# A third buffer of one-hot keys in the first layer of a two-layer graph network

## The diff under test

There are three buffers of one-hots, used in turn. Comparison n waits until the counts of sub-step n - 3 are built. Two comparisons stand ahead of the loop, and in the loop comparison n + 2 stands ahead of the other work of sub-step n. The space of the one-hots grows by half.

```diff
-    LAG, TURNED = 2, 10
+    LAG, TURNED, HOT_RING = 2, 10, 3
...
-        KEYS, HOTS = NW * HALVES, 2 * GW * 128 * HALVES
+        KEYS, HOTS = NW * HALVES, HOT_RING * GW * 128 * HALVES
...
-        all_hots = window_space[:, 2 * KEYS:2 * KEYS + 2 * HOTS].rearrange("p (q i w k h) -> p q i w k h", q=2, i=2, w=GW, k=128)
+        all_hots = window_space[:, 2 * KEYS:2 * KEYS + 2 * HOTS].rearrange("p (q i w k h) -> p q i w k h", q=HOT_RING, i=2, w=GW, k=128)
...
-                    ge(dve, s_built, n - 1)
+                    ge(dve, s_built, n - HOT_RING + 1)
                     full = [128, 2 * GW, 128, HALVES]
-                    V.tensor_tensor(all_hots[:, n % 2].rearrange("p i w k h -> p (i w) k h"),
+                    V.tensor_tensor(all_hots[:, n % HOT_RING].rearrange("p i w k h -> p (i w) k h"),
...
-                onehots(0)
+                for n in range(HOT_RING - 1):
+                    onehots(n)
                 for t in range(T + LAG):
                     for g in range(NG):
-                        onehots(NG * t + g + 1)
+                        onehots(NG * t + g + HOT_RING - 1)
...
-                            ins = M.matmul(BP[:, w * 128 + FIRST[h]:w * 128 + P], col_hot[:, n % 2, w, :, h],
-                                           row_hot[:, n % 2, w, FIRST[h]:P, h], start=(h == 0), stop=(h == HALVES - 1))
+                            ins = M.matmul(BP[:, w * 128 + FIRST[h]:w * 128 + P], col_hot[:, n % HOT_RING, w, :, h],
+                                           row_hot[:, n % HOT_RING, w, FIRST[h]:P, h], start=(h == 0), stop=(h == HALVES - 1))
```

## The computation

```python
def _L0_gnn_ref(x, src, dst, W_in, b_in, W_out, b_out, W_root, b_root):     # SAGE, both directions
    x_in = mean over edges into a node of x[src]   @ W_in.T + b_in
    x_out = mean over edges out of a node of x[dst] @ W_out.T + b_out
    return 0.5 * x_out + 0.5 * x_in + x @ W_root.T + b_root

def _L1_gnn_ref(x, src, dst, W, att_src, att_dst, bias):                    # attention
    h = x @ W
    e = leaky_relu((h @ att_src)[src] + (h @ att_dst)[dst], 0.2)
    alpha = exp(e - seg_max(e)[dst]) / sum of the same over the edges into dst
    return segment_sum(h[src] * alpha[:, None], dst) + bias

x = layernorm(x + _L0_gnn_ref(x, ...))
x = layernorm(x + _L1_gnn_ref(x, ...))
```

## Where the time went without the edit

| what | value |
|---|---|
| time, median of 3 runs | 527.46 us (526.98 to 530.27) |
| the profiled execution, its own time | 528.43 us |
| its span | 526.5 us |
| TensorE (PE) busy in the span | 470.2 us, 89% |
| VectorE (DVE) busy in the span | 457.2 us, 87% |
| ScalarE (ACT) busy in the span | 228.8 us, 43% |
| one degree addition, line 915 | 0.481 us, 120 of them |
| one eviction of counts, line 644 | 0.707 us, 125 of them |

### One profiled run, no edit

How to read it: one execution, slowest core, us unless ns; L and a number is a source line. 1 busy time by engine, 2 the same in 40 slices (tenths; PEclk the granted TensorE clock), 3 DMA queues, 4 the chain that set the end, 5 groups by cost and what they waited for, 6 DMA issues and landing times. The chain is left out here.

```text
span 526.5 us, 12537 instructions
## 1 busy us (share of the span) xinstructions
PE 470.2 (89%) x5277; PEld 400.4 (76%) x5277; DVE 457.2 (87%) x798; ACT 228.8 (43%) x510; POOL 27.8 (5%) x39
## 2 busy tenths in 40 slices
PE   2337999889989999999999999999799999999992
PEld 1216987677777878777887876586699999999992
DVE  5969899999999989989989995785888989898943
ACT  1244697666666656666666673136930000000000
POOL 2420000000000000000000000121000101010100
PEclk9857999999999999999999999999799999999997
DMA  9311466546546466554565552006254644636101
GB/s 193 83 29 62 128 158 187 159 128 173 141 133 181 127 169 131 142 180 135 154 131 156 152 165 63 1 14 237 65 188 126 182 155 129 209 107 208 49 1 29
DMA packets 109742, 67.91 MB, mean 129 GB/s; under 512 B 82718, under 2 KB 105981, under 8 KB 109681
## 3 DMA queue, kind: packets, MB, share of 16 engines
q1 hardware_dynamic: 108890, 65.58, 44.8%
q10 hardware_dynamic: 310, 0.83, 0.5%
q0 software_dynamic: 480, 0.64, 0.5%
HBM read 24.07 MB, written 22.49 MB: 88 GB/s over the span
## 5 line engine op out<-in xcount | busy, mean ns | idle before, releaser
L902 DVE TENSOR_TENSOR window_space<-iota_b,window_space 128x2560 bf16<-128x2560 bf16 x125 | 185.5, 1484 | 3.3 <-PE bank L1410 3.0
L1547 PEld LDWEIGHTS bank<-H,AT 125*125 125x125 f32 x1250 | 141.1, 190 | 0.7 <-issue 0.2
L1547 PE MATMUL bank<-H,AT 125*125 125x129 f32 x1250 | 141.0, 276 | 0.0
L644 ACT ACTIVATE AT<-bank 128x625 bf16<-128x625 f32 x125 | 88.3, 707 | 95.4 <-PE bank L1410 95.2
L1420 PE MATMUL bank<-AT,parts 125*128 125x125 bf16 x1875 | 123.6, 218 | 0.6 <-ACT sums_in L667 0.6
L1090 DVE SCALAR_TENSOR_TENSOR AT<-sums_out,p_big,AR 125x625 f32<-125x625 f32 x125 | 102.4, 866 | 9.8 <-PE bank L1547 8.3
L1420 PEld LDWEIGHTS bank<-AT,parts 125*128 125x128 bf16 x1875 | 106.5, 97 | 2.2 <-issue 1.2
L1410 PEld LDWEIGHTS bank<-window_space 128*128 128x128 bf16 x1250 | 70.1, 99 | 44.3 <-issue 21.9
L1410 PE MATMUL bank<-window_space 128*128 128x125 bf16 x1250 | 81.8, 212 | 16.9 <-DVE window_space L902 15.4
L1433 PE MATMUL bank<-AR,parts 125*128 125x500 bf16 (+1 forms) x252 | 58.4, 354 | 0.1
L915 DVE TENSOR_TENSOR all_rc<-all_rc,AT 125x625 uint16<-125x625 uint16 x120 | 57.7, 481 | 0.6 <-ACT AT L644 0.6
(11 more groups left out here) (156 smaller groups left out, 350.5 us busy)
## 6 DMA issues: line engine op xcount, KB each, us to landing
counts_t<-AT SPq DMA_DIRECT2D x25, 800.0 KB, 3.4
AR<-counts_t SPq DMA_DIRECT2D x25, 800.0 KB, 4.8
X<-in_x_dram SPq DMA_DIRECT2D x1, 1400.0 KB
out_dram<-S SPq DMA_DIRECT2D x5, 280.0 KB
S<-in_src_dram ACTq DMA_DIRECT2D x1, 360.9 KB
S<-in_dst_dram SPq DMA_DIRECT2D x1, 360.9 KB
flat_keys<-S ACTq DMA_DIRECT2D x1, 360.9 KB
AR<-counts_t SPq DMA_TRANSPOSE x12, 5.5
```

Source lines behind the costliest of these rows:

```text
L644: act.activation(at[t % 4][:, :, g * w:(g + 1) * w].rearrange("p h (w l) -> p h w l", l=WN), slots(BP, 128).rearrange("p w (l h) -> p h w ...
L902: V.tensor_tensor(all_hots[:, n % 2].rearrange("p i w k h -> p (i w) k h"), iota_b[:, :, :].rearrange("p (a k) h -> p a k h", a=1).broadca ...
L1547: ins = M.matmul(bank[g % 4][0:P, i * FS5:i * FS5 + D + 1], Vs[n % SLOTS][:, i, :], H[:, h, :], start=False, stop=(h == T - 1 and i in (2, ...
```

## Measured

Run time went down by 1.4%.

The changed kernel takes 520.45 us, the median of 20 runs, against 527.66 us for the kernel before, also of 20 runs. The ratio is 0.9858 with a 95% interval of 0.9841 to 0.9875, so about 7.5 us (6.6 to 8.4) are gone.

A forecast was written before the change was run, and what follows sets the result against it. Layer 1 was taken as limited by VectorE from about 72 to 158 us, then by TensorE. The sum was 527.5 - 2.0 + 0.9 = 526.4, set to 526.0 us for short waits, range 523.0 to 528.8.

The forecast's parts named there:

- The step that failed: Layer 1 from about 160 us on: TensorE is full and the limit, so a longer lead buys nothing there.
- One-hots earlier by one comparison and one degree addition: Layer 1 until TensorE becomes the limit: one-hots reach TensorE earlier by 1.48 + 0.48 = 2.0 us, a gain.
- 0.9 us lost at the start: First sum, near 50 us: delayed 1.4 us by one more comparison before X's last split; 0.49 us waited anyway.
- A clock held low for longer behind the pause near 50 us: Strongest way to end slower: TensorE's longer pause holds its clock low, costing more than 2.0 us gained, some 529 us.
- Some short waits of TensorE late in layer 1: Late in layer 1: some short TensorE waits may go too, taking the forecast from 526.4 to 526.0 us.

## Review

### Why the prediction was wrong

The prediction was 526.0 us with a range of 523.0 to 528.8; the kernel takes 520.45 us. The direction was right, and the size was not, as one step had the mechanism wrong.

**Main cause of the measured outcome.** About 7.5 us are gone, and the largest piece, 3.95 us, lies in the second half of layer 1. There TensorE was held up by late one-hots, and a lead of two comparisons ended that. VectorE worked through its list in order, and in most tiles it stood at the addition of a mean which TensorE finishes only at the end of the same sub-step (up to 1.3 us); with that wait moved away it stood, behind three tiles, at reciprocals that need ScalarE's last row sums (1.5 us). With two buffers it had one comparison in hand, and TensorE's closest counts start 1.94 us apart; after the wait the mean's addition (0.35 us), a comparison (1.48 us) and the degrees (0.48 us) and sums (up to 0.67 us) between two comparisons did not fit any more, so one to three counts in a row came late. With three buffers a part of these waits remains, but the next one-hots already lie there. VectorE at the mean, 150 to 305 us, before and then after (who waited for whom: us in all, times, longest):

```profile
DVE X L948 <- PE bank L1441: 9.3, 14, 1.3
```

```profile
DVE X L948 <- PE bank L1442: 2.8, 3, 1.3
```

Shown by the traces: sub-steps 59 to 124, counted between the starts of their evictions, fell from 144.29 to 140.34 us. Shown by an experiment: with two buffers, and both waits moved later in VectorE's order, they took 140.20 us. The rest of the gain was won earlier in layer 1, where the comparison is the limit (the first of the terms below).

**The step that failed: that TensorE is the limit from about 160 us on, being full, so that a longer lead buys nothing there.** That was read from a busy time of 20.00 of 20 us in 165:185; the next stretch, 185:205, had 19.41. Over the whole second half before, 143.22 of 145 us were shown busy, so 1.78 us of idle time; but 3.95 us were lost. The rest was covered by the modelled ends of the sums' products: at 188.68 us the count began when its one-hots were ready, 0.15 us after the comparison's end, and just where the product before it was said to end. The weight loads showed it: 0.45, 0.73 and 0.78 us idle ahead of three counts in a row, which came 0.16, 0.43 and 0.47 us late. The Trainium skill says, in "Perfetto Trace Analysis", Identifying the Most-Contended Engine, that the busy share of the matrix products is not a good measure of how close TensorE is to its limit, and that the busy share of the weight loads is one of two measures to use instead. The trace agrees: the same work became about 2.8% shorter (145 to 141 us), while the products' share could rise only from 98.8% to 100% (143.22 of 145, 141.00 of 141); the weight loads' went from 78.4% to 81.4% (113.67 of 145, 114.74 of 141).

A row that spoke against the step was on the page before: VectorE waited 13.6 us for the means. No term of the prediction counts it.

```profile
L948 DVE SCALAR_TENSOR_TENSOR X<-bank,deg_in,H 125x128 f32<-125x128 f32 x25 | 8.6, 349 | 13.6 <-PE bank L1441 13.6
```

VectorE's wait also delayed what stood behind it in its list: the comparison at 187.05 us had its buffer free and started only behind the mean.

**Term by term.**
- One-hots earlier by one comparison and one degree addition, 2.0 us, until TensorE is the limit: right where the comparison is the limit. Sub-steps 14 to 49 fell by 2.13 us, and with the lead of two kept to the first half alone by 2.14. The lead was won once and kept: counted from sub-step 14, the evictions of sub-steps 29, 42 and 50 are all earlier by 1.94 or 1.95 us. From 49 to 59 another 0.97 us fell, which no term had. With two buffers and the mean's addition one sub-step later 0.53 us of it came back; what gave the rest is not shown.
- 0.9 us lost at the start, as the last split of X stands one comparison later: the wait is there, 2.14 us of the weight loads against 0.16 us before, and counted from the first comparison the first sum starts 13.63 us in, instead of 12.22, so 1.4 us later, as forecast. What the first 15 sub-steps lose by it stays open. They took 31.80, 32.54, 32.67 and 33.38 us in the four profiles of kernels whose order there is that of before, and 32.57, 33.95 and 34.16 us in three with the lead of two, 1.0 us more on average; but the granted clock differs among them (0.68 to 1.00 in 50:55), and the ranges overlap.
- A clock held low for longer behind the pause near 50 us, 529 us: not in the profile that took 520.05 us. The pause came, the count behind it took 1.05 us, as the one at that place took 1.00 us before, and the granted clock from 50 to 60 us was 0.83 in both. In the changed kernel's profile of 526.74 us it was 0.66 there, and the first 15 sub-steps took 35.47 us; so the clock can stay low for longer, but even that run, whose tail was slower as well, was no slower than the kernel before.
- Some short waits of TensorE late in layer 1 that may go too, about 0.4 us in the sum: the right effect, with no cause given and at a tenth of its 3.95 us.

Layer 1 as measured in two profiles gives 0.57 - 2.13 - 0.97 - 3.95 = -6.48 us, where the times give a gain of 6.6 to 8.4 us; about 1 us is left open. The two profiles differ elsewhere too: the first comparison starts 1.29 us later in the one after the change (at 39.45 us; among the kernels with two buffers at 38.16 to 39.47), and what lies behind the last eviction takes 211.74 us instead of 214.84. This tail goes with the clock granted in 365:385: 214.53 to 214.84 us in three profiles at 0.83, 213.37 to 213.54 in three at 0.91, 211.74 in the one at 1.00. As 0.83 and 0.91 each come with two and with three buffers, no effect of the change on it is shown.

### What to carry to other kernels

Measure a stretch of a pipeline by the spacing of a piece of work that occurs once per step, and compare it with the closest spacing that the same stretch shows; here a TensorE shown busy for 98.8% of the time was late at 15 of 65 steps. When an engine works through a list in order, look for every place in the list that waits for something only just started elsewhere: how many steps of lead lie in front of the next consumer decided here whether that wait was free. A deeper buffer covered such waits, and so did moving the waiting instructions later, which costs no memory; in the second half the two gains were the same gain and didn't add (140.34 us, 140.20 us, and 140.20 us with both).

### What the runs showed that was not expected

The stretches repeat to 0.02 us from run to run where the granted clock is 1.00 (59 to 124: 144.29 and 144.30 with a lead of one there, 140.34 or 140.35 in three profiles with a lead of two), while 18 of the 20 times of the changed kernel spread from 518.6 to 521.9 us. The same order of work took 33.38 us for the first 15 sub-steps in the kernel before, with a granted clock of 0.68 in 50:55, and 31.80 us with the lead of two in the second half only, at 1.00; so the start can hide a change of under 2 us unless stretches are compared.
